# Token numbers written by ScalarE, and first-stage shared units spaced 3.15 instead of 2.9 tenths of a group's period

**Trace summary.** One profiled execution on the slowest core, in us unless ns is written; L12 is line 12 of the kernel. 1 busy time (PEld: TensorE's weight loads), 2 busy tenths in 40 slices (PEclk: granted clock), 3 DMA queues, 4 the chain that ended last, 5 costly groups with the idle time before them and its releaser, 6 DMA issues.

```text
span 909.1 us, 26372 instructions
## 1 busy us (share of the span) xinstructions
PE 841.9 (93%) x8206; PEld 738.6 (81%) x8206; DVE 612.2 (67%) x2096; ACT 533.2 (59%) x1564; POOL 472.5 (52%) x621
## 2 busy tenths in 40 slices
PE   3998879999999978999998999997899999999998
PEld 3877768999999966777676777775798999999997
DVE  5886645777777346776867877666466777777433
ACT  4665413666666557877868776675433666666311
POOL 4477661444444335564676767675552444444541
PEclk9998998999999979999999999999999999999999
DMA  7543343434442641132122010212335444443799
GB/s 224 175 126 100 130 153 112 124 124 131 133 126 94 135 70 26 26 49 48 37 72 77 32 49 31 79 54 77 114 127 147 152 131 131 134 125 106 127 204 249
DMA packets 70260, 99.05 MB, mean 109 GB/s; under 512 B 9120, under 2 KB 58528, under 8 KB 69856
## 3 DMA queue, kind: packets, MB, share of 16 engines
q0 software_dynamic: 29120, 51.36, 22.1%
q1 hardware_dynamic: 41008, 46.01, 17.6%
HBM read 53.36 MB, written 46.23 MB: 110 GB/s over the span
## 4 chain that ended last, share of the span: by engine, by line
PE 54%; DVE 4%; issue 3%; ACT 3%; DVEq 1%; POOL 1%; DMA 1%; ACTq 0%; POOLq 0%
PE PSA L1662 8%; PE PSA L1610 8%; PE PSA L1718 7%; PE PSA L1624 5%; PE PSA L1738 3%; PE PSA L1680 3%; PE PSA L1787 3%; PE PSA L1772 2%; PE PSA L1816 2%; PE PSA L1567 2%; PE PSA L1670 2%; PE PSA L1645 2%; PE PSA L1797 1%; PE PSA L1726 1%; PE PSA L1807 1%
## 5 line engine op out<-in xcount | busy, mean ns | idle before, releaser
L1039 POOL DMA_INDIRECT expert_out<-MEM,DEST x142 | 136.3, 960 | 166.9 <-ACT MEM L1232 163.6
L1662 PE MATMUL PSA<-EGUh,MEMR 128*128 x568 | 173.1, 346 | 4.6 <-DVE MEMR L1452 3.4
L1610 PE MATMUL PSA<-MEMR,SGUh 128*128 128x256 f32 (+1 forms) x768 | 167.4, 302 | 8.8 <-issue 3.7
L1023 POOL DMA_INDIRECT expert_in<-MEM,POSU x112 | 116.5, 1040 | 64.7 <-issue 25.4
L1610 PEld LDWEIGHTS PSA<-MEMR,SGUh 128*128 128x128 f32 (+1 forms) x768 | 123.1, 185 | 13.7 <-issue 8.1
L1662 PEld LDWEIGHTS PSA<-EGUh,MEMR 128*128 128x128 f32 x568 | 102.6, 187 | 10.7 <-issue 8.4
L1610 PE MATMUL PSA<-MEMR,SGUl 128*128 128x256 f32 (+1 forms) x384 | 109.2, 284 | 1.2 <-issue 1.2
L1662 PE MATMUL PSA<-EGUl,MEMR 128*128 x284 | 91.6, 322 | 0.0
L1452 DVE TENSOR_TENSOR MEMR<-PSA,MEMR 128x256 fp32r<-128x256 f32 x142 | 60.4, 425 | 45.6 <-ACT MEMR L1212 45.1
L1218 ACT ACTIVATE MEM<-PSA 128x176 f32<-128x176 f32 x142 | 45.3, 319 | 74.4 <-issue 46.5
L1533 DVE TENSOR_TENSOR MEM<-PSA,CN 128x1024 f32<-128x1024 f32 x64 | 77.3, 1210 | 14.9 <-PE PSA L1738 14.7
(11 more groups left out here) (198 smaller groups left out, 2280.4 us busy)
## 6 DMA issues: line engine op xcount, KB each, us to landing
MEM<-expert_in SPq DMA_DIRECT2D x142, 129.5 KB
X<-expert_out POOLq DMA_DIRECT2D x30, 512.0 KB, 7.4
turned<-MEM SPq DMA_DIRECT2D x8, 512.0 KB
MEM<-turned SPq DMA_DIRECT2D x8, 512.0 KB, 4.3
out<-X SPq DMA_DIRECT2D x16, 256.0 KB, 4.6
X<-in_L_attn_x SPq DMA_DIRECT2D x7, 512.0 KB, 6.9
expert_out<-MEM,DEST POOLq DMA_INDIRECT x142
expert_in<-in_pads SPq DMA_DIRECT2D x17, 129.5 KB
```

What stands on the lines that cost most here:

```text
L1023: pool.indirect_dma_start(out=xs_d, out_offset=bass.IndirectOffsetOnAxis(ap=POSU[:, k, i:i + 1], axis=0), in_=XN[n.xn][:, c, :], in_offset ...
L1039: pool.indirect_dma_start(out=y_d[f], out_offset=bass.IndirectOffsetOnAxis(ap=DEST[:, j:j + 1], axis=0), in_=YS[j % YSD], in_offset=None). ...
L1610: last = mm(t[0:h, w * HALF:(w + 1) * HALF], SGU[b][:, w, k, j * P:j * P + h], XT[slot][a][:, k, hf * HALF:(hf + 1) * HALF], start=i == 0, ...
L1662: last = mm(t[:, 0:2 * HE], XGR[j % 2][a][:, k, :], EGU[b][:, bass.ds(e, 1), k, :], start=i == 0, stop=i == 3 * KD - 1)
```

**Timings so far.**

| what | value |
|---|---|
| time, median of 3 | 910.94 us (910.93 to 911.29) |
| the profiled execution | 910.93 us, span 909.1 us |
| granted TensorE clock, mean | 0.983 |
| TensorE busy (matmuls) | 841.9 us, 93% |
| VectorE busy | 612.2 us, 67% |
| ScalarE busy | 533.2 us, 59% |
| GpSimd busy | 472.5 us, 52% |

**Computes.**

```python
x = x + 0.5 * ffn(layernorm(x))        # stage "feed" and "experts", f = 0
x = x + deltanet(layernorm(x))         # stage "attend"
x = x + 0.5 * ffn(layernorm(x))        # f = 1

def ffn(xf):                           # 8 experts, top 2, hidden 176; shared expert, hidden 352
    probs = softmax(xf @ gate_w.T)
    weights, indices = top_k(probs, 2); weights = weights / weights.sum(-1)
    g, u = xf @ w_gate[e], xf @ w_up[e]
    out = sum over chosen e: weights * ((silu(g) * u) @ w_down[e])
    return out + sigmoid(xf @ shgate_w) * ((silu(xf @ shw_gate) * (xf @ shw_up)) @ shw_down)
```

**Change tried.** Four edits, all for the first block's routing but the first, which is for every group of kind "F" (the first block's). The copy of the token numbers from the constants into column D of XN moves from GpSimd's `place` to ScalarE's `weights`, and with it the signal `s_row`; for the third block's groups (kind "R") it stays. The first 31 units are spaced 3.15 instead of 2.9, so that fewer of them stand between the steps of a group and five instead of three come behind the last group's rank. `place` stands at 23.5 instead of 24.5. The scatters of group 0 wait for two downs fewer; those of the other groups for as many beyond those already in order as before.

```diff
-                + [lambda q=q: [self.add("scatter", r[0], *x, self.downs(f, x)) for x in q] for q in self.rows(f)])
+                + [lambda q=q: [self.add("scatter", r[0], *x, self.downs(f, g, x)) for x in q] for q in self.rows(f)])
...
-    def downs(self, f, x):
+    def downs(self, f, g, x):
         if self.phase == "attend":
             return 0
-        return self.units - len(self.pending) + (1 if f == 0 else (2 * x[0] + x[1]) * 2 // 3)
+        return self.units - len(self.pending) + ((1 if g > 0 else -1) if f == 0 else (2 * x[0] + x[1]) * 2 // 3)
...
-            todo = list(zip((-6, 3, 5, 9, 9.5, 14, 16.5, 17, 17.5, 21.5, 24.5, *(25 + 1.25 * i for i in range(2 * GT))), self.before(f, g) + self.route(f, g)))
+            todo = list(zip((-6, 3, 5, 9, 9.5, 14, 16.5, 17, 17.5, 21.5, 23.5, *(25 + 1.25 * i for i in range(2 * GT))), self.before(f, g) + self.route(f, g)))
...
-                   [(12.5 + 2.9 * u, s) for u, s in enumerate(units[:head])])
+                   [(12.5 + 3.15 * u, s) for u, s in enumerate(units[:head])])
...
             def place(r):
                 n = norms[r]
                 q = n.f * NG + n.g
-                pool.wait_ge(s_e2, q + 1)
-                nc.gpsimd.tensor_copy(XN[n.xn][:, :, D], CN[:, C_TOK + n.g * GT:C_TOK + (n.g + 1) * GT]).then_inc(s_row, 1)
+                if n.kind == "R":
+                    pool.wait_ge(s_e2, q + 1)
+                    nc.gpsimd.tensor_copy(XN[n.xn][:, :, D], CN[:, C_TOK + n.g * GT:C_TOK + (n.g + 1) * GT]).then_inc(s_row, 1)
                 pool.wait_ge(s_row, q + 1)
                 pool.wait_ge(s_pos, q + 1)
...
                 a(XN[n.xn][:, :, D + 2], GAP[:, :], ACT.Tanh, scale=0.5)
+                if n.kind == "F":
+                    if n.g == 0:
+                        act.wait_ge(s_tables, 16)
+                    a(XN[n.xn][:, :, D], CN[:, C_TOK + n.g * GT:C_TOK + (n.g + 1) * GT], ACT.Copy).then_inc(s_row, 1)
                 a(SGC[:, n.g * GT:(n.g + 1) * GT], LG[:, :, E], ACT.Tanh, scale=0.5).then_inc(s_e2, 1)
```

**After the run.** Change in run time: +0.41%.

The changed kernel takes 915.8 us in the median (28 runs, 911.17 to 920.19), beside 912.06 us for the kernel before on the same chips (28 runs). The ratio is 1.0041, 95% interval 1.0026 to 1.0055: slower by 0.41%, 3.7 us. The profiled execution took 916.49 us, its span is 914.7 us against 909.1.

The account below looks back on a forecast made before the run. TensorE was taken to set the first routed stage's end, paced by GpSimd. Half of GpSimd's 5 us reaches TensorE, -2.5, with the rest about level: 908.6 us, range 904.5 to 913.0.

Parts of the forecast that it names:

- TensorE sets the end of the stage, 10 us after GpSimd's last row scatter: First routed stage: GpSimd issues its last scatter at 134.89, TensorE finishes at 144.99; TensorE sets the end, GpSimd paces it.
- GpSimd's stream ends about 5 us earlier, and half of that reaches TensorE (-2.5 us): First routed stage: copy removed, 4.8 us at most, and 1.5 us less waiting for shared downs; TensorE gains 2.5.
- More units put together at the end give back 1 us or cost it; the rest is about level: End of first routed stage: more units together behind the scatters, where the clock was 0.50; 1 us either way.
- The waits at the rank matmul grow by 1 to 2 us: First routed stage, TensorE: fewer units between routing steps, so waits of 7.0 us may grow by 1 to 2.
- The strongest way to slower: Thinner cover at the rank matmul: TensorE idle for two further 2 us stretches, then half clock; 914.5 us; slower 0.23.

**Why the prediction was wrong.**

The forecast was 908.6 us, range 904.5 to 913.0; the kernel takes 915.8. It forecast the wrong sign.

**The main cause.** A shared unit is a block of TensorE's work for the shared expert, 2.26 us where nothing hinders it (from 118.07 to 120.33 us in the kernel before, from one unit's down matmuls to the next). The rank is the small matmul that places a group's tokens in the experts' lists. The wider spacing takes two shared units from ahead of the last group's rank and puts them behind it, where TensorE is the last engine to finish. The kernel before with only that tail is slower by 0.69% (ratio 1.0069, 1.0046 to 1.0091); with only the thinner middle it is level (0.9997, 0.9979 to 1.0016). The profiles show the same. From the last rank to the end of the last shared matmul, three kernels with the old spacing took 29.3 to 31.8 us (mean 30.7, 8 units), three with the wider one 33.9 to 36.9 (mean 35.1, 10 units): 4.4 us more, about two units' own time. The last rank came only 1.0 us earlier in the mean (115.3 against 114.4). The difference, 3.4 us, is about the measured loss of 3.7.

**A part of it goes by the count.** The two units also hold back the small matmul that counts the experts' tokens, with the slot table on VectorE, the pad writes and the first fetch of expert rows behind it. With the count moved back to three units behind the last rank, the changed kernel goes from 1.0041 to 1.0015 and the kernel with only the tail from 1.0069 to 1.0034: 2.4 us (0.26% of 910) and 3.2 us (0.35%), about half or more of the loss each time. The intervals of each pair overlap, so the share is rough, but both pairs move the same way. This part stands on the ratios alone. In the profiles the changed kernel took 33.9 us from the last rank to the last shared matmul with the count late or early, and the two units' own time fills the loss. So by which path a later count costs time isn't shown. TensorE waited for a fetch only in the kernel with the tail alone (0.80 us). In others it waited behind the last rank for VectorE, which had the slot table and the shared units' products in one queue: 0.7 us in the changed kernel, but 1.7 with its count early. Where TensorE's idle gaps fall, told at the end, also differs from kernel to kernel and wasn't held fixed.

Point by point:

- *TensorE sets the end of the stage, 10 us after GpSimd's last row scatter.* Right, and it should have decided the sign: what is moved to behind the last rank lies on the path that sets the end. In the changed kernel's profile the gap to the last scatter grew to 12.7 us (138.47 to 151.21).
- *GpSimd's stream ends about 5 us earlier, and half of that reaches TensorE (-2.5 us).* This step failed. The 5 us came from the token copy, 0.60 us in each of 8 groups or 4.8 at most, and from 1.5 us less waiting of the scatters for shared downs. In four groups the copy stood behind the statistics and its removal saved at most 0.38 us (0.74 us from the statistics' last operation to the scatter before, 0.36 after). In three it stood between two scatters and cost 0.17 (1.44 us from start to start against 1.27), and in the first group moving it saved nothing (1.70 us before, 1.71 with the copy moved alone). That is about 2 us at most and not 4.8. The waits for downs stayed, 8.4 against 8.6 us. Other waits took even these back: a scatter waited 5.0 us once for ScalarE's token copy, and the last scatter started at 138.47 instead of 134.89 us. With the copy's move and the shorter first wait alone it started at 135.3, and that kernel was not faster (1.0014, 0.9996 to 1.0033). Nor did an earlier end of the scatters bring TensorE's forward: with `place` put back alone the last scatter started at 134.1, 0.8 us earlier than in the kernel before, and the stage still ended 3.4 us later.
- *More units put together at the end give back 1 us or cost it; the rest is about level.* This step was mis-sized, and it is the one that turned the sign. It had three units moved there; they are two. The tail alone costs 6.3 us (0.69% of 910), the spacing as a whole 3.3 (ratio 1.0036, 1.0011 to 1.006). I never asked what two units cost on the engine that finishes last, nor what hangs on their order. The count needs nothing but the last group's members, and it stood behind every unit that the spacing put ahead of it.
- *The waits at the rank matmul grow by 1 to 2 us.* The wait at the rank fell from 7.0 to 0.7 us. That at the transpose of the router's logits rose from 1.3 to 7.0, and that at the router's matmul from 0.2 to 2.5. Together these waits for other engines went from 8.5 to 10.2 us in this pair of profiles, near the size forecast, but at other places; and the thin middle by itself costs nothing (0.9997).
- *The strongest way to slower: thinner cover leaves TensorE idle at the rank matmul, then at half clock, 914.5 us.* Near in time by luck, wrong in mechanism: the loss lies behind the last rank, and the clock was at its lower level for a shorter time than before.
- *Place earlier.* Not priced in the forecast. Undone alone it changed little (1.0036, 1.0016 to 1.0056, against 1.0041).

What stays open: how the 1.1 to 1.3 us that remain with the old spacing (1.0012 and 1.0014, both intervals reach 1) divide between the copy, the place and chance; by which path the count costs time; and why the tail alone measured more than the whole spacing (1.0069 and 1.0036, whose intervals overlap).

**What to carry to other kernels.**

When a parameter that spaces filler work is changed, write down the order it gives at the end of the stage, and look for the small steps there on which the next stage depends: a count, a table, a fetch. Filler moved there costs its own time if its engine is the last to finish, and may cost more by holding back such a step: here some 2 to 3 us for a count that came about 10 us late. Filler taken from the middle, where the engine waits on others in any case, bought nothing. Time saved on an engine that is not the last to finish should be counted at nothing until a run with that saving alone shows it.

**What the runs showed of the hardware.**

While GpSimd's scatters ran, TensorE at times got its matmuls only in bursts about 1.44 us apart, and the trace shows nothing it waited for. These lines of the changed kernel's timeline of TensorE each stand behind such a gap; those between are left out:

```profile
128.40 0.28 PE L1616 MATMUL PSA<-MEMR,SGUl 128*128 128x256 f32 x1 [0.81 <-issue]
129.82 0.39 PE L1616 MATMUL PSA<-MEMR,SGUh 128*128 128x256 f32 x1 [0.43 <-issue]
131.26 1.22 PE L1630 MATMUL PSA<-SD,MEM 128*128 128x256 f32 x4 [0.83 <-issue]
132.72 0.25 PE L1645 MATMUL PSA<-MEM,CN 128*128 128x8 f32 x1 [0.23 <-issue]
134.17 0.37 PE L1616 MATMUL PSA<-MEMR,SGUh 128*128 128x256 f32 x1 [0.74 <-issue]
135.61 0.40 PE L1616 MATMUL PSA<-MEMR,SGUh 128*128 128x256 f32 x2 [0.60 <-issue]
```

A unit that takes 2.26 us elsewhere took 5.3 us in such an episode (126.00 to 131.26 us, from one unit's down matmuls to the next) and up to 6.9 in the kernel before (130.39 to 137.25). After it the granted clock was 0.50 (137 to 140 us in the changed kernel), which is 1.2 GHz of the two levels 1.2 and 2.4. The gaps can go on for some 3 us behind the last scatter: with the spacing put back alone that one started at 138.37 us, and a gap of 1.12 us ended at 141.32. Behind the last rank the kernel with only the thinner middle had one episode (131 to 135 us), the kernel before two (123 to 128 and 132 to 137), the changed kernel one long one (127 to 137). Where they fall differs between kernels that differ by a few instructions, and it may be a part of why the 28 runs of one kernel spread over 9 us; that wasn't tested. The Trainium skill (CRC Debugging, Comparing the Two Runs) names queue 14 as that of the sequencers' instruction refills, and the profile has packets on such a queue (59, 0.48 MB); that late refills behind the scatters' traffic make the gaps was not tried here.
